# A four-layer kernel of attention and expert layers on one core: the last layer's router one tile closer to its attention, its first scatters ahead of two 1/std, the second layer's shared expert wholly beside its scatters

## The chip, the cores and the metric

The kernel runs on one core of one Trainium2 chip. The metric is the device time of one execution in microseconds. Names: PE is TensorE, PEld its weight load, DVE is VectorE, ACT is ScalarE, POOL is GpSimd, SP is the engine that only issues DMAs.

## What is computed

`x` has 2048 tokens of 128 numbers, the context 4 x 77 tokens of 128. Four layers in sequence, each of them a cross attention and a feed-forward part (the first two and the last of experts), everything in float32:

```python
x = x + jnp.tanh(g_xattn[0]) * _L0_xattn_ref(_layernorm(x, axis=-1), ctx_1024, ...)
x = x + jnp.tanh(g_ffn[0]) * _L0_ffn_ref(_layernorm(x, axis=-1), ...)   # shared expert + 1 of 8 experts per token
...
def _L1_ffn_ref(x_bsD, router_DE, ...):       # the second layer
    scores_aE = x_aD @ router_DE              # 8 experts, the best one is taken, gate = sigmoid
    ...
    shared_aD = jax.nn.silu(x_aD @ ws1_DF) * (x_aD @ ws3_DF) @ ws2_FD       # F = 352
    out_aD = shared_aD + routed_out_EaD.sum(axis=0)
...
def _L3_ffn_ref(x, router_w, ...):            # the last layer
    probs = jax.nn.softmax(xf @ router_w, axis=-1)
    w, idx = lax.top_k(probs, 2)              # 2 of 16 experts, capacity 320 tokens each
    ...
```

## The kernel before

The tokens lie in 16 tiles of 128 (TILES), in four groups of 512 (GROUPS), in SBUF (`x`). Each engine has its own instruction stream, written out by hand; semaphores link them. Layers are numbered 0 to 3 in the code: the second layer is `l == 1`, the last is `l == 3`.

**Second layer, experts.** The phases are ("shared", 1, part 0), ("routed", 1), ("shared", 1, part 1), then the keys of the third layer (`keys_phase2`). `group_range` gives part 0 the groups 0 to 2 and part 1 the group 3. A group is up and gate products on PE (L1075, L1076, three chunks of F = 352), Silu on ACT (L1465), the product with the gate on DVE (L2118), down products on PE (L1094, 24 matmuls) and the addition to x on DVE (L2105). Beside part 0 DVE forms the routing, and POOL issues 16 indirect DMAs (L2438), the scatters of the tokens into `sorted_in`, sorted by expert. SP waits for all of them, loads the sorted tiles (L593), and PE, ACT and DVE run 23 tiles of the routed experts (L1151, L1163, L1173 on PE; the weights are copied by DVE, L2151); SP stores the results (L598). Then POOL gathers them with 16 indirect DMAs (L2304), four for each group of tokens, and DVE adds each group to x (`add_routed`, L1605 to L1610). `keys_phase2` runs meanwhile: PE L711, L725, L737, their copies on DVE (L1660, L1671, L1677) and ACT (L1250, L1253, L1256). SP moves parts of its results within SBUF (L577). In DVE's stream the additions of the four groups stand between these copies; the first tile of the next attention is normalised (L1560) behind the last of them.

**Last layer, attention.** 16 tiles in turn, software-pipelined over the engines: in iteration t ACT copies the transposed probabilities of tile t (L1317), writes the second layer norm of tile t - 4 (L1414, into `keys`, what the router and the experts read), and forms the exponentials of tile t + 1 (L1311, 8 instructions), then copies outT of t - 2 (L1325) and xnT of t + 3 (L1288). PE transposes that layer norm of tile t - LAG, LAG = 5 (L813) together with the probabilities of tile t (L815, before which it stands); ACT copies it behind L1317 (L1320). The router's logits of tile t - 3 are formed in `project(t)` (L859) ahead of the output projection (L862), and DVE copies them (L1805) in `new_x(t)`, before x is updated (L1581) and its mean and variance taken (L1574, L1577). POOL computes for each tile 1/std and -mean/std in three instructions (`tile_rstd`, L2312, L2314, L2317).

**Last layer, router.** The tokens are split in two halves of 8 tiles (HALF). For the first half the choice of experts is spread over the attention: `choice_tops(h, c, ...)` picks expert c for some tiles (L1958 to L1965), `choice_counts` and `choice_ranks` count (L1971, L1972, PE L1030 to L1033, DVE L1978, L1979), `choice_local` and `choice_bases` (L1984, L1990 to L1993) and `choice_places` (L1999 to L2005) end with `pos`, the row to which each token goes, and `pos_ready`. `choices_tail` on PE and `router_phase` on ACT transpose the last tiles (L1047, L1438) and form the last logits (L1052); DVE then does the second half's choice in one piece (L1911 on). POOL issues 16 scatters for the first half (L2446, first choice of tiles 0 to 7, then the second choice), then 16 for the second. SP waits for the first 16, loads (L593), and 16 routed steps of 4 tiles follow; a gather (L2453) and a weighted sum (`combine_phase`) end the kernel. In POOL's stream all 16 `tile_rstd` of the attention precede the first scatter. The order at the end of DVE's attention:

```python
                if l == 3:
                    new_x(TILES - 3, 1)
                    choice_local(0)
...
                scale_out(TILES - 1, 1)
                if l == 3:
                    choice_bases(0)
                    new_x(TILES - 2, 0)
                    choice_places(0, 0)
                new_x(TILES - 1, 1)
```

## Time and profile before

| | |
|---|---|
| Time, median of 3 runs | 873.56 us (870.64 to 876.1) |
| The profiled execution | 870.81 us, its span 869.0 us |
| TensorE clock granted, mean | 0.924 |
| PE busy | 723.1 us (83%), 4940 instructions |
| PEld busy | 597.6 us (69%) |
| DVE busy | 527.3 us (61%) |
| ACT busy | 450.7 us (52%) |
| POOL busy | 426.3 us (49%) |

The span is the time from the first to the last instruction in the trace; the execution's own time is 1.8 us longer. Busy shares are averages over stages that have different limits: a change in one stage is read in that stage.

### The profile page before, as it was taken

Reading aid. Unit: us, or ns where it says so; the run is one execution under the profiler, and the core shown is the slowest. Engines: PE = TensorE matmul, PEld = TensorE weight load, DVE = VectorE, ACT = ScalarE, POOL = GpSimd, SP = SyncE. Lnnn points to the kernel's source line nnn. Section 1 sums busy time; section 2 is a strip of 40 time slices with the busy share of each in tenths; the row PEclk is TensorE's granted clock in tenths of the full one; section 3 lists DMA queues with packets and bytes.
Section 4 is the critical chain, followed back from the end, with each engine's and each line's share of the span. In section 5 each row is a group of like instructions: output and inputs, shape, how many; then the busy total and the mean of one; then the engine's idle time right before and its main releaser. Section 6 shows DMA issues by size and latency. Waiting matters only on the chain.

```text
span 869.0 us, 16212 instructions
## 1 busy us (share of the span) xinstructions
PE 723.1 (83%) x4940; PEld 597.6 (69%) x4941; DVE 527.3 (61%) x1505; ACT 450.7 (52%) x1444; POOL 426.3 (49%) x620
## 2 busy tenths in 40 slices
PE   4899998899975999987899979999895998519930
PEld 3678874699953888865787757777674777419930
DVE  5477764356565999963343677777433677745562
ACT  4467652233353666663343369999732777205520
POOL 2477874479875455517000635666433122473464
PEclk9699999999996999999899989999997999659975
DMA  9971108143270000022111140000430000025641
GB/s 285 253 221 50 49 25 252 52 140 118 86 171 3 2 1 2 2 65 84 49 54 42 55 117 1 2 2 2 122 87 1 1 1 2 16 90 173 179 117 55
DMA packets 91382, 65.85 MB, mean 76 GB/s; under 512 B 21156, under 2 KB 82246, under 8 KB 91318
## 3 DMA queue, kind: packets, MB, share of 16 engines
q1 hardware_dynamic: 81924, 45.31, 18.5%
q0 software_dynamic: 6992, 18.63, 6.4%
q10 hardware_dynamic: 2402, 1.12, 0.5%
q8 instruction: 33, 0.54, 0.2%
q14 instruction: 31, 0.25, 0.1%
HBM read 45.82 MB, written 16.68 MB: 72 GB/s over the span
## 4 chain that ended last, share of the span: by engine, by line
PE 60%; ACT 18%; DVE 9%; POOL 5%; issue 5%; DMA 2%; ACTq 0%; POOLq 0%; DVEq 0%; SPq 0%
PE psum L1163 12%; PE psum L841 7%; PE psum L1173 6%; ACT probs L1311 5%; PE psum L815 5%; PE psum L786 5%; ACT region_c L1311 4%; PE psum L1094 4%; ACT probsT L1317 4%; PE psum L798 3%; PE psum L1075 2%; PE psum L1076 2%; PE psum L1151 2%; PE psum L766 2%; POOL sorted_in L2446 2%
## 5 line engine op out<-in xcount | busy, mean ns | idle before, releaser
L1317 ACT ACTIVATE probsT<-psum 128x640 f32<-128x640 f32 x112 | 88.0, 786 | 52.0 <-PE psum L815 51.7
L2144 DVE TENSOR_TENSOR hid<-hid,psum 96x128 f32<-96x128 f32 (+1 forms) x85 | 40.9, 504 | 87.6 <-ACT hid L1496 87.6
L2312 POOL TENSOR_SCALAR tile_var<-tile_mv 128x1 f32<-128x1 f32 x80 | 17.8, 223 | 144.7 <-DVE tile_mv L1577 144.2
L1163 PE MATMUL psum<-xnT,region_r 128*128 128x128 f32 (+1 forms) x644 | 81.8, 280 | 1.5 <-DVE region_r L2151 1.5
L1163 PEld LDWEIGHTS psum<-xnT,region_r 128*128 128x128 f32 (+1 forms) x644 | 75.9, 190 | 3.1 <-ACT xnT L1491 1.2
L1496 ACT ACTIVATE hid<-psum 96x128 f32<-96x128 f32 (+1 forms) x85 | 35.8, 449 | 77.7 <-PE psum L1163 77.7
L1311 ACT ACTIVATE probs<-psum,row_max 128x77 f32<-128x77 f32 x256 | 72.7, 471 | 4.0 <-DVE row_max L1740 4.0
L2304 POOL DMA_INDIRECT xn_all<-sorted_out,pos x32 | 32.1, 1002 | 75.8 <-DMA sorted_out<-y_out 66.6
L786 PE MATMUL psum<-keys,qT 128*128 128x308 f32 x192 | 63.3, 458 | 1.9 <-DVE qT L1782 0.9
L841 PE MATMUL psum<-region_a,probsT 128*128 128x72 f32 (+1 forms) x480 | 63.2, 280 | 1.6 <-DVE x L1581 1.6
L841 PEld LDWEIGHTS psum<-region_a,probsT 128*128 128x128 f32 x480 | 58.8, 194 | 2.6 <-DVE x L1581 2.5
L815 PE MATMUL psum<-ident,probs 128*128 128x128 f32 x320 | 48.8, 285 | 5.2 <-ACT probs L1303 2.7
L815 PEld LDWEIGHTS psum<-ident,probs 128*128 128x128 f32 x320 | 38.1, 146 | 17.9 <-POOL probs L2399 9.5
L2314 POOL TENSOR_TENSOR rstd<-tile_var,minus_half 128x1 f32<-128x1 f32 x80 | 45.4, 568 | 6.8 <-POOL tile_var L2312 0.2
L2381 POOL TENSOR_TENSOR region_a<-region_c,region_a 128x1232 f32<-128x1232 f32 x16 | 41.3, 2584 | 6.9 <-DVE psum L1748 6.9
L786 PE MATMUL psum<-keys,xnT 128*128 128x308 f32 x128 | 42.1, 456 | 2.8 <-ACT probs L1311 2.5
L1740 DVE TENSOR_REDUCE row_max<-psum 128x8 f32<-128x616 f32 x48 | 38.3, 799 | 10.1 <-PE psum L786 8.9
L2438 POOL DMA_INDIRECT sorted_in<-xn_all,pos x32 | 31.2, 976 | 26.1 <-DVE pos L2083 16.9
L1311 ACT ACTIVATE region_c<-psum,row_max 128x77 f32<-128x77 f32 x128 | 43.7, 604 | 0.0
L786 PEld LDWEIGHTS psum<-keys,qT 128*128 128x128 f32 x192 | 35.6, 205 | 11.6 <-issue 3.9
L1751 DVE TENSOR_REDUCE row_max<-psum 128x8 f32<-128x616 f32 x49 | 39.0, 796 | 7.0 <-PE psum L798 5.9
L2118 DVE TENSOR_TENSOR keys<-keys,psum 128x512 f32<-128x512 f32 (+1 forms) x28 | 19.1, 686 | 39.0 <-ACT keys L1465 39.0
(327 smaller groups left out, 2013.0 us busy)
## 6 DMA issues: line engine op xcount, KB each, us to landing
region_b<-in_L_ffn_up_weights POOLq DMA_DIRECT2D x9, 512.0 KB, 4.2
keys<-in_L_ffn_down_weights POOLq DMA_DIRECT2D x9, 512.0 KB, 4.1
region_a<-in_L_ffn_W SPq DMA_DIRECT2D x2, 2048.0 KB
sorted_in<-y_out SPq DMA_DIRECT2D x2, 2048.0 KB, 11.3
region_a<-sorted_in SPq DMA_DIRECT2D x16, 256.0 KB, 3.2
sorted_out<-region_a SPq DMA_DIRECT2D x16, 256.0 KB, 2.4
xin<-sorted_in SPq DMA_DIRECT2D x46, 64.0 KB, 1.8
sorted_out<-y_out SPq DMA_DIRECT2D x46, 64.0 KB, 1.5
```

The costliest lines, as they stand in the source:

```text
L786: last = mm(o, q[:, :], keys[:, at_k:at_k + UW // 2], start=True, stop=True)
L815: last = tr(psum[:, TRANSPOSED + i * P:TRANSPOSED + (i + 1) * P], P_SLOTS[l][k][:, c:c + P], ident[:, :])
L841: last = mm(bank(OUT, h * w, (h + 1) * w), pT, values[l][:, ds(b * (units * NC * w) + (h * NC + i) * w, w)], start=i == 0, stop=i == NC - 1)
L1163: last = mm(bank(2 * w + k, (i * C + c) * P, (i * C + c + 1) * P, parts=cn), up_now[l][k][:, (2 * i + w) * F + c0:(2 * i + w) * F + c0 + c ...
L1173: last = mm(bank(6, i * D, (i + 1) * D), hid[k][0:cn, (i * C + c) * P:(i * C + c + 1) * P], down_w[l][0:cn, ds(e * (C * D) + c * D, D)], s ...
L1311: last = run(P_SLOTS[l][k][:, i * SK:(i + 1) * SK], bank(2 * (k % 2) + i // 4, (i % 4) * SK, (i % 4 + 1) * SK), ACT.Exp, bias=row_max[k][: ...
L1317: last = run(probsT[k][:, :], psum[:, TRANSPOSED:TRANSPOSED + TW], ACT.Copy)
L1740: nc.vector.tensor_reduce(row_max[p][:, :].rearrange("p (a h) -> p a h", a=2), src, AX.X, ALU.max, negate=True)\
L1751: nc.vector.reduce_max(row_max[p][:, :].rearrange("p (a h) -> p a h", a=2), src, AX.X).then_inc(s["row_max_done"], 1)
L2144: last = tt(hid[k][0:parts, a:b], hid[k][0:parts, a:b], bank(2 + k, a, b, parts=parts), ALU.mult)
L2314: tt(rstd[:, ds(t, 1)], tile_var[k][:, :], minus_half[:, 0:1], ALU.pow).then_inc(s["rstd_ready"], 1)
L2381: tt(bias1_masked[t % 2].rearrange("p (h k) -> p h k", k=SK), bias1[:, q * 2 * UW:(q + 1) * 2 * UW].rearrange("p (h k) -> p h k", k=SK), m ...
```

## The change

It has two parts. In the second layer `group_range` gives part 0 all four groups; part 1 has none left, and only the gather. In the last layer everything of the router comes one tile earlier in the attention: LAG is 4, the logits belong to tile t - 2, the first half's counting is called one tile (in places two) earlier, and `choice_local` and `choice_bases` stand in the iteration of tile 15, `choice_places(0, 0)` behind `new_x(13)`. ACT writes the second layer norm of tile t - 3 at the end of iteration t in place of that of t - 4 behind the first copy, and PE transposes it behind the probabilities. On POOL the last two `tile_rstd` (tiles 14 and 15) stand behind the second and the fifth scatter.

```diff
-        def group_range(kind, part):
+        def group_range(kind, part, l):
...
-            return range(0, GROUPS - 1) if part == 0 else range(GROUPS - 1, GROUPS)
+            first = GROUPS if l == 1 else GROUPS - 1
+            return range(0, first) if part == 0 else range(first, GROUPS)
...
-        LAG = {0: 4, 1: 4, 3: 5}
+        LAG = {0: 4, 1: 4, 3: 4}
@@ PE, transpose_probs
+                    if streamed and l < 3:
+                        second_norm(t - LAG[l])
                     for i, c in enumerate(CHUNKS):
                         last = tr(psum[:, TRANSPOSED + i * P:TRANSPOSED + (i + 1) * P], P_SLOTS[l][k][:, c:c + P], ident[:, :])
+                    if streamed and l == 3:
+                        last = second_norm(t - LAG[l])
                     last.then_inc(s["probsT_psum"], 1)
@@ PE, project
-                        if 3 <= t < TILES - 2:
-                            if t == 3:
+                        if 2 <= t < TILES - 2:
+                            if t == 2:
                                 pe.wait_ge(s["router_in"], ROUTER_IN[3])
                             pe.wait_ge(s["probsT_sbuf"], z["probsT_sbuf"] + t + 3)
-                            mm(bank(OUT, 136, 152), xnT_of[3][:, (t - 3) * P:(t - 2) * P], router_w[:, :], start=True, stop=True)
-                        if t in (TILES - 4, TILES - 3):
-                            ranks(0, t - (TILES - 4))
+                            mm(bank(OUT, 136, 152), xnT_of[3][:, (t - 2) * P:(t - 1) * P], router_w[:, :], start=True, stop=True)
+                        if t in (TILES - 5, TILES - 4):
+                            ranks(0, t - (TILES - 5))
@@ ACT, attention of the last layer
                             probs_copy(t, 0, k)
-                            if exists(t - 4, TILES):
-                                second_norm(l, t - 4, z)
                             if exists(t + 1, TILES):
                                 exps(t + 1, 0, 1 - k)
                             if exists(t - 2, TILES):
                                 out_copy(t - 2)
                             if exists(t + 3, TILES):
                                 normalised(t + 3, 1 - k)
+                            if exists(t - 3, TILES):
+                                second_norm(l, t - 3, z)
@@ DVE, attention of the last layer
-                            if t in (TILES - 7, TILES - 6):
-                                choice_tops(0, t - (TILES - 7), 0, HALF // 2)
+                            if t in (TILES - 8, TILES - 7):
+                                choice_tops(0, t - (TILES - 8), 0, HALF // 2)
+                            if t == TILES - 4:
+                                choice_tops(0, 0, HALF // 2, HALF)
                             if t == TILES - 3:
-                                choice_tops(0, 0, HALF // 2, HALF)
-                            if t == TILES - 2:
                                 choice_counts(0, 0)
                                 choice_tops(0, 1, HALF // 2, HALF)
+                            if t == TILES - 2:
+                                choice_counts(0, 1)
                             if t == TILES - 1:
-                                choice_counts(0, 1)
+                                choice_local(0)
+                                choice_bases(0)
...
                     new_x(TILES - 3, 1)
-                    choice_local(0)
+                    choice_places(0, 0)
...
                 if l == 3:
-                    choice_bases(0)
                     new_x(TILES - 2, 0)
-                    choice_places(0, 0)
                 new_x(TILES - 1, 1)
@@ POOL
-                    for i in range(TILES // 2):
+                    for i in range(TILES // 2 - (l == 3)):
                         body(i)
...
+                                if (h, c, t) in ((0, 0, 2), (0, 0, 5)):
+                                    last_tile = TILES - 2 + (t == 5)
+                                    tile_rstd(last_tile, last_tile % 2, in_attention, in_attention)
                                 pool.indirect_dma_start(sorted_in[h], bass.IndirectOffsetOnAxis(ap=pos[c][:, t:t + 1], axis=0),
```

The tail of the router (`choices_tail`, `router_phase`) has four tiles left in place of five.

First place, PE, end of the second layer's part 0 and the start of the routed experts. Before (L1076 is an up product, L1094 the down products of a group, L1151 the first transposes of the routed experts):

```order
L1076 MATMUL psum<-region_a,region_b 128x512
L1094 MATMUL psum<-region_b,keys 128x128 x12
L1075 MATMUL psum<-region_a,region_b 96x512
L1076 MATMUL psum<-region_a,region_b 96x512
L1094 MATMUL psum<-region_b,keys 128x128 x12
L1151 MATMUL psum<-ident,xin 128x128 x2
```

After (L1081 and L1082 are the up and gate products, L1100 the down products, L1159 the transposes):

```order
L1081 MATMUL psum<-region_a,region_b 96x512
L1082 MATMUL psum<-region_a,region_b 96x512
L1081 MATMUL psum<-region_a,region_b 128x512
L1082 MATMUL psum<-region_a,region_b 128x512
L1081 MATMUL psum<-region_a,region_b 128x512
L1082 MATMUL psum<-region_a,region_b 128x512
L1100 MATMUL psum<-region_b,keys 128x128 x12
L1081 MATMUL psum<-region_a,region_b 96x512
L1082 MATMUL psum<-region_a,region_b 96x512
L1100 MATMUL psum<-region_b,keys 128x128 x12
L1159 MATMUL psum<-ident,xin 128x128 x2
```

A whole group, six up and gate products and a set of down products, now stands ahead of the first routed transposes; it has left its place ahead of the keys of the third layer.

Second place, ACT, two iterations of the last layer's attention (`keys` is the second layer norm, `region_c` its transposed copy). Before:

```order
L1317 ACTIVATE probsT<-psum 128x640
L1320 ACTIVATE region_c<-psum 128x128
L1414 ACTIVATE keys<-x,minus_mean,rstd 128x128
L1311 ACTIVATE probs<-psum,row_max 128x77 x8
L1325 ACTIVATE outT<-psum 128x128
L1288 ACTIVATE xnT<-psum 128x128
L1317 ACTIVATE probsT<-psum 128x640
```

After:

```order
L1325 ACTIVATE probsT<-psum 128x640
L1328 ACTIVATE region_c<-psum 128x128
L1319 ACTIVATE probs<-psum,row_max 128x77 x8
L1333 ACTIVATE outT<-psum 128x128
L1296 ACTIVATE xnT<-psum 128x128
L1420 ACTIVATE keys<-x,minus_mean,rstd 128x128
L1325 ACTIVATE probsT<-psum 128x640
```

The layer norm has moved from ahead of the exponentials to behind the copy of xnT, the last thing before the next tile's probabilities.

Third place, POOL, from the last tiles of the attention to the scatters. Before:

```order
L2317 TENSOR_SCALAR minus_mean<-tile_mv,rstd 128x1
L2312 TENSOR_SCALAR tile_var<-tile_mv 128x1
L2314 TENSOR_TENSOR rstd<-tile_var,minus_half 128x1
L2317 TENSOR_SCALAR minus_mean<-tile_mv,rstd 128x1
L2446 DMA sorted_in<-keys,pos 4096x128 x32
```

After:

```order
L2325 TENSOR_SCALAR minus_mean<-tile_mv,rstd 128x1
L2458 DMA sorted_in<-keys,pos 4096x128 x2
L2320 TENSOR_SCALAR tile_var<-tile_mv 128x1
L2322 TENSOR_TENSOR rstd<-tile_var,minus_half 128x1
L2325 TENSOR_SCALAR minus_mean<-tile_mv,rstd 128x1
L2458 DMA sorted_in<-keys,pos 4096x128 x3
L2320 TENSOR_SCALAR tile_var<-tile_mv 128x1
L2322 TENSOR_TENSOR rstd<-tile_var,minus_half 128x1
L2325 TENSOR_SCALAR minus_mean<-tile_mv,rstd 128x1
L2458 DMA sorted_in<-keys,pos 4096x128 x27
```

Two sets of three small instructions have gone behind the second and the fifth of the 32 scatters.

## Rows read from the trace of the kernel before

**Rows 1.** The page: its part 4, the chain that ended last, by engine.
```profile
PE 60%; ACT 18%; DVE 9%; POOL 5%; issue 5%; DMA 2%; ACTq 0%; POOLq 0%; DVEq 0%; SPq 0%
```

**Rows 2.** Stretches: us; PE, PEld, DVE, ACT, POOL busy us (count), PE clock, DMA share.
```profile
409.00:416.00 7.00, 0.36 (x3) 0.18 (x1) 1.80 (x3) 0.00 (x0) 3.00 (x3) 0.75 0.18 56
474.00:483.00 9.00, 7.60 (x35) 4.44 (x34) 2.06 (x3) 1.89 (x4) 5.56 (x6) 1.00 0.16 46
488.53:504.37 15.84, 15.84 (x161) 13.63 (x161) 12.87 (x41) 8.78 (x17) 7.97 (x8) 1.00 0.22 60
688.00:716.00 28.00, 25.42 (x182) 21.51 (x180) 20.41 (x84) 20.61 (x78) 6.33 (x18) 1.00 0.01 2
743.82:744.68 0.86, 0.86 (x6) 0.86 (x5) 0.77 (x4) 0.00 (x0) 0.58 (x2) 0.50 0.00 0
746.42:747.78 1.36, 0.98 (x3) 0.61 (x3) 1.24 (x5) 0.85 (x4) 0.00 (x0) 0.50 0.00 0
```

**Rows 3.** Timeline, second layer, around the start of its routed experts: start, us, engine, line.
```profile
406.21 2.94 PE L1094 MATMUL psum<-region_b,keys 128*128 128x128 f32 x24 [1.40 <-DVE keys L2118]
...
415.80 0.45 PE L1151 MATMUL psum<-ident,xin 128*128 128x128 f32 x1 [6.64 <-DMA xin<-sorted_in]
...
416.95 2.68 PE L1163 MATMUL psum<-xnT,region_r 128*128 128x128 f32 x12
```

**Rows 4.** Timeline, second layer, from the end of its routed experts to the third layer.
```profile
473.62 1.02 PE L1075 MATMUL psum<-region_a,region_b 128*128 128x512 f32 x2
...
483.12 8.46 PE L711 MATMUL psum<-ctxT,region_a 128*128 128x308 f32 x32
...
495.39 0.94 POOL L2304 DMA_INDIRECT xn_all<-sorted_out,pos  x1 [0.31 <-issue]
...
504.37 0.74 DVE L1605 SCALAR_TENSOR_TENSOR x<-xn_all,tanh_g,x 128x512 f32<-128x512 f32 x1
...
509.24 0.59 DVE L1560 TENSOR_SCALAR xin<-x,mean_var,rstd 128x127 f32<-128x127 f32 x2
```

**Rows 5.** DMA issues between 474 and 500 us: line, kind, count, KB, median us to landing.
```profile
xn_all<-sorted_out,pos POOLq DMA_INDIRECT x16, 2.5
```

**Rows 6.** DMA issues between 236 and 262 us (the first layer's gathers).
```profile
region_c<-rel_dram SPq DMA_DIRECT2D x4, 616.0 KB, 9.0
xn_all<-sorted_out,pos POOLq DMA_INDIRECT x16, 4.9
```

**Rows 7.** Timeline, last layer's attention, one tile in the middle.
```profile
706.38 0.70 ACT L1317 ACTIVATE probsT<-psum 128x640 f32<-128x640 f32 x1 [0.83 <-PE psum L815]
...
707.14 0.49 ACT L1414 ACTIVATE keys<-x,minus_mean,rstd 128x128 f32<-128x128 f32 x1
...
707.52 1.83 ACT L1311 ACTIVATE probs<-psum,row_max 128x77 f32<-128x77 f32 x8
...
709.57 0.33 PE L760 MATMUL psum<-ident,xin 128*128 128x128 f32 x1 [0.47 <-ACT outT L1325]
...
711.05 0.70 ACT L1317 ACTIVATE probsT<-psum 128x640 f32<-128x640 f32 x1 [0.83 <-PE psum L815]
```

**Rows 8.** Timeline, VectorE, last layer's attention, the first early pick of an expert.
```profile
713.36 0.21 DVE L1959 TENSOR_REDUCE rm_m<-region_r 128x4 f32<-128x64 f32 x1
...
714.83 0.79 DVE L1740 TENSOR_REDUCE row_max<-psum 128x8 f32<-128x616 f32 x1
```

**Rows 9.** Timeline, last layer, from its attention to the first half's last scatter.
```profile
749.76 0.20 DVE L2005 CAST pos<-rm_pf 128x8 int32<-128x8 f32 x1
...
752.56 1.12 POOL L2446 DMA_INDIRECT sorted_in<-keys,pos  x1 [0.48 <-issue]
...
764.57 0.17 DVE L2005 CAST pos<-rm_pf 128x8 int32<-128x8 f32 x1
...
771.78 0.96 POOL L2446 DMA_INDIRECT sorted_in<-keys,pos  x1 [0.31 <-issue]
```

**Rows 10.** The instructions of line 2438, the second layer's scatters and the first's.
```profile
DMA to landing us min/median/max: 2.2/2.2/6.5
```

More of the change, by code:

```diff
@@ L319, in flamingo_kernel @@
             if kind in ("shared", "dense"):
-                groups = len(group_range(kind, part))
+                groups = len(group_range(kind, part, l))
                 jobs = groups * len(chunks(FFN[l]["F"]))
@@ L1061, in shared_steps @@
                 C = len(cs)
-                groups = group_range(kind, part)
+                groups = group_range(kind, part, l)
                 def up(g, c):
@@ L1099, in shared_phase @@
             def shared_phase(kind, part, l, z):
+                groups = group_range(kind, part, l)
+                if not groups:
+                    return
                 up, down = shared_steps(kind, part, l, z)
-                groups = group_range(kind, part)
                 if kind == "shared" and part == 0:
@@ L1430, in router_phase @@
                 if l == 3:
-                    for a, b in ((TILES - 5, TILES - 2), (TILES - 2, TILES)):
-                        done = a > TILES - 5
+                    for a, b in ((TILES - 4, TILES - 2), (TILES - 2, TILES)):
+                        done = a > TILES - 4
                         if done:
@@ L1449, in shared_phase @@
                 C = len(cs)
-                groups = group_range(kind, part)
+                groups = group_range(kind, part, l)
                 tail = kind == "shared" and part == 0
@@ L2094, in shared_phase @@
                 C = len(cs)
-                groups = group_range(kind, part)
+                groups = group_range(kind, part, l)
                 def new_x(g):
```

34 lines of the change are left out of this document (17 added, 17 removed).

## The prediction

> **What bounds the kernel now.** The chain that ended last says which engine carries the end: PE 60%, ACT 18%, DVE 9%, POOL 5% of the span of 869.0 us [rows 1]. That is a mean over stages, so I read the two stages touched. In the timeline around the second layer's scatters PE's last shared products start at 406.21 and take 2.94 us, then it waits 6.64 us for the first sorted tile, until 415.80 [rows 3]; the stretch from 409 to 416 shows PE busy for 0.36 of 7 us and a mean granted clock of 0.75, between the two levels [rows 2]. So PE has a hole there. Behind the routed experts the last group runs alone on PE, from 473.62 to the first keys product at 483.12: 9.50 us [rows 4].
>
> In the last layer's attention one tile takes 711.05 - 706.38 = 4.67 us. ACT writes the layer norm at 707.14 and starts the exponentials at 707.52, PE waits for ACT's outT until 709.57 (0.47 us), ACT waits 0.83 us for PE's transposes [rows 7]: the loop goes through ACT and PE, and the norm, 0.38 us start to start, stands in it while 0.83 us are empty a little later. DVE is busy for 20.41 of 28 us, PE for 25.42 [rows 2]. At the end POOL is the last link: the first half's positions are written at 749.76, the first scatter starts at 752.56, the 16th at 771.78 (1.281 us apart), and only then may the sorted rows be loaded [rows 9]. The routed experts and the gathers behind that keep their length, so what these three places give, the kernel gains.
>
> **Second layer, start of the routed experts.** The moved group needs 9.50 us alone; PE is busy in 7.60 of 9.00 us there [rows 2], so woven among other groups, with no waits, I estimate 9.50 x 7.60 / 9.00 = 8.0 us. PE then ends about 409.15 + 8.0 = 417.1. The transposes that started at 415.80 come 1.3 us later. DVE's update of x and two weight copies, 1.80 us in all [rows 2], follow: the first weights are there after some 1.3 us, at 418.4, so the first products start there and not at 416.95. But those took 2.68 us for 12 [rows 3], at a clock just raised from idle; PE now arrives busy, and a step of 12 needs half of that, 1.3 to 1.5. 416.95 + 2.68 = 419.63 becomes about 419.8: a loss of 0.2, between 0 and 1.5 us.
>
> **Second layer, its end.** PE is free 9.5 us earlier for the keys products. The gathers are not: the 16th is issued at 495.39 and lands 2.5 us later [rows 4, 5], at 497.9. The last addition to x, now at 504.37, can follow then if DVE is done with the work ahead of it. From the first addition (488.53) to the last (504.37) PE is busy all the time and DVE for 12.87 of 15.84 us [rows 2]: PE set the pace there, and its work now comes 9.5 us earlier. The first addition needs the fourth gather, issued twelve places of 1.3 us before the last, so landed by 482.3; 482.3 and 12.87, with some waiting for later gathers and for PE, is 495.2 to 497.5. So the last addition comes at 498.1, when its gather is there, 6.3 us earlier, and the 4.87 us from there to the normalisation at 509.24 [rows 4] stay. Bounds: the keys' work hidden not at all gives 0, all of the group 9.5. Net of the 0.2 above: 6.1 us; I take 5.9. What is late next is the gather itself, POOL's issue.
>
> Beside the last gathers SP will now copy the finished parts of the keys (L577); before, this began only with the last gather. In the first layer, where four copies of 616 KB run beside them, gathers take 4.9 us and not 2.5 [rows 6, 5]. The Trainium skill (DMA: Bandwidth & Descriptors, SWDGE vs HWDGE vs iDMA) says that queues of both kinds end in the same engines, which alternate between them, and this speaks against the change: if it holds here as in the first layer, the last gathers land 2.4 us later and the part gives 3.5 in place of 5.9. No row shows these copies beside more than the last gather, and they are smaller than 616 KB.
>
> **Last layer, attention.** Removed from the loop: 0.38 us per tile. For the norm to be hidden it must be ready before PE's last transpose; it starts 0.15 us or so behind xnT's copy and its 0.49 us end within the 0.83. From tile 5 to tile 15 are ten periods: 3.8 us. PE's spare time falls from 0.47 to 0.09 us. DVE is busy 20.41 / 28 x 4.67 = 3.40 us of a tile and would have 0.89 left in 4.29. A pick of experts costs 714.83 - 713.36 = 1.47 us [rows 8] and now hides in 1.27 spare with little delay; four of them (tiles 8, 9, 12, 13), the last with 0.4 us of counting, stick out by 0.6 each, less 0.1 each that PE spares: -1.8 us. Streaming starts one tile earlier, one more transpose and copy: -0.1. I take +2.0, bounds -0.5 (DVE binds wherever it has more) and +3.8.
>
> **Last layer, tail.** `choice_local` (0.77 us) and `choice_bases` (1.24) [rows 2] now stand before the update of tile 13 instead of behind it; DVE had waited there for the projection, so they delay it by an estimated 0.4 us. The projection of tile 13 no longer has the counting matmuls ahead of it. Positions: local starts right behind tile 13's statistics at 743.82, that update began 0.8 us earlier, at 743.0. It becomes 743.4. From an update to the positions are 749.96 - 747.78 = 2.2 us, so `pos` is ready at 745.6 and the first scatter, 0.5 behind it, starts at 746.05: 6.5 us earlier. Then two sets of `tile_rstd` go between the scatters. Nothing shows a POOL instruction straight behind a scatter. From below a set costs its three instructions, about 1.1; from above 2.6, the time between `pos` (749.96) and the first scatter, in which POOL ended one set and did another [rows 9]. I take 1.7: 3.4 for two. Do their statistics wait? Tile 14's are there at about 748.5, as POOL comes to it; tile 15's about 1 us later, the queue reaches it at 754. So the 16th scatter moves by 6.5 - 3.4 = 3.1 us, between 1.3 and 4.3.
>
> What waits behind: tile 15's norm leaves POOL at about 755.2 and not 752.1, and with it the second half's positions, now at 764.57 [rows 9], move to 767.7. The 17th scatter is then due at 769.9. It is close, but 2 us spare. The experts' numbers and first weights, which SP's load hides today, move by the same 3 us and still come before the first products.
>
> **Sum.** 5.9 + 2.0 + 3.1 = 11.0 us. From the profiled execution, 870.81 (span 869.0 and 1.8 around it), that is 859.8. That execution lies 2.75 below the median of 873.56, so I put the median at 873.56 - 11.0 = 862.6 us, 1.3% less.
>
> **Rivals.**
> 1. The attention gets no shorter. DVE at 20.41 of 28 us and PE at 25.42 are both near their own limit once ACT is relieved; the picks make DVE the bound. For it: PE's spare 0.47 us against a saving of 0.38. Against it: outside four tiles DVE has 0.9 spare. It gives 9.0 to 8 us: 864.6 to 865.6.
> 2. The second layer's end is held by the gathers and DVE's stream. DVE's work from 482.3 on is dense; if every copy waits a little for PE or for a gather with landing 4.9 us, 5.9 becomes 1 to 3.5. Total 6.1 to 8.6, middle 7.2: 866.4. Against it: the gathers have 6.4 us to spare (497.9 against 504.37).
> 3. The POOL queue keeps less than I think: sets of 2.6 us, and the second half's chain meeting the 17th scatter and the experts' weights. Tail 1, total 8.5 or less, with DVE's delays 7: 866.6.
> 4. Slower: a POOL instruction behind an indirect DMA waits until its transfers have landed. Place: the two sets among the scatters. Price: 1.7 and the landing, 2.2 us by the median, 6.5 at most [rows 10], twice. With the median that is 7.8 in place of 3.4, 4.4 off the gain: still faster. It decides from 7.2 us for a set, (11.0 + 3.4) / 2; with 6.5 a set is 8.2, in all 16.4 - 14.4 = 2 us slower: 875.6. Against it: a scatter starts 0.31 us behind the one before, with that one in flight.
>
> **How the numbers follow.** Forecast 48% (gain 9 to 13: 860.6 to 864.6), rival 1 22%, rival 2 15%, rival 3 10%, rival 4 5%. A measurement of this kernel tells about 1%, 8.7 us, from no change. Faster by more takes the forecast and half of rival 1 (its price lies on the line): 0.59. Same: the rest of rival 1 and rivals 2 and 3, 0.36. Slower: 0.05. The range leaves out the slower case and a little on each side: from 857 (bounds of 9.5 - 0.2, 2.0 and 4.3, a gain of 15.6, with part of the runs' spread) to 869.5.
>
> **What the changed profile would show.** Right: between the second layer's shared experts and the first routed transposes PE waits under 1 us, and the first 12 products take under 1.6; no shared products behind the routed experts, and the last L1605 of that layer under 30 us behind the first gather's issue but within 1 us of the last gather's landing; a tile of the last attention 4.3 us apart on ACT's probabilities, with DVE's idle gone in the tiles with picks; the first scatter some 2.5 us after the last tile's attention products begin; two gaps of about 2 us in the scatters. Wrong: a tile still 4.6 us, with ACT waiting for PE's L813; gaps of 5 us or more on POOL; the last gather landing in 5 us; or DVE's second-half positions later than the 17th scatter.

## The result and the profile after

The changed kernel takes 862.35 us (median of four runs, 857.73 to 866.67), the kernel before beside it 874.66 us (four runs, 870.64 to 876.1). The ratio is 0.9877, with a 95% interval from 0.9844 to 0.991. The prediction was 862.6 us, 1.3% less.

The profiled execution has a span of 855.9 us where before had 869.0: 13.1 us less. Not all of it belongs to the change. I measured both traces from fixed points. The column "predicted" is that of the prediction's sum.

```
stretch                                               before   after   gain  predicted
start to the second layer's second shared down step   400.25   397.05   3.20   none: the code there is the same
from there to the third layer's normalisation         108.99   103.23   5.76   5.9
from there to the last layer's first row maximum      160.82   162.35  -1.53   none
from there to the copy of tile 15's probabilities      68.98    68.05   0.93   2.0
from there to the 16th scatter                         32.74    29.21   3.53   3.1
from there to the routed experts' first transposes      6.00     5.37   0.63   none
from there to the end                                  91.22    90.64   0.58   none
```

So the change is worth about 10 us in this pair of traces, and 3.2 us are the spread between two executions of the same code.

The chain that ended last, by engine, has hardly moved [rows 1]:

```profile
PE 59%; ACT 17%; DVE 9%; POOL 6%; issue 5%; DMA 3%; ACTq 0%; POOLq 0%; DVEq 0%; SPq 0%
```

The timeline of TensorE around the start of the second layer's routed experts, against [rows 3]:

```profile
404.88 2.84 PE L1100 MATMUL psum<-region_b,keys 128*128 128x128 f32 x24
...
410.84 2.94 PE L1100 MATMUL psum<-region_b,keys 128*128 128x128 f32 x24 [1.40 <-DVE keys L2125]
413.62 0.27 PE L1159 MATMUL psum<-ident,xin 128*128 128x128 f32 x1
...
415.25 1.57 PE L1171 MATMUL psum<-xnT,region_r 128*128 128x128 f32 x12 [0.60 <-DVE region_r L2159]
...
416.76 1.49 PE L1171 MATMUL psum<-xnT,region_r 128*128 128x128 f32 x12
```

The 6.64 us of waiting for the first sorted tile are gone: the fourth group's down step (410.84) ends as the first transposes start. The first products wait 0.60 us for the weights that VectorE copies. Put 3.2 us later, to stand beside the trace of before, they start at 418.45; the prediction had 418.4. Twelve of them take 1.57 us where the kernel before needed 2.68: the granted clock is 1.00 in them (415.25 to 416.76), and was 0.54 before (416.95 to 419.63), where TensorE came out of the wait. The second step begins 0.39 us later than before did (predicted 0.2).

The end of that layer, from the timelines of POOL and VectorE, against [rows 4], and the landing of the gathers, against [rows 5]:

```profile
473.51 0.99 POOL L2312 DMA_INDIRECT xn_all<-sorted_out,pos  x1 [64.34 <-DMA sorted_out<-y_out]
...
492.83 0.94 POOL L2312 DMA_INDIRECT xn_all<-sorted_out,pos  x1 [0.30 <-issue]
```
```profile
495.39 0.75 DVE L1611 SCALAR_TENSOR_TENSOR x<-xn_all,tanh_g,x 128x512 f32<-128x512 f32 x1 [0.94 <-DMA xn_all<-sorted_out,pos]
...
500.28 0.60 DVE L1566 TENSOR_SCALAR xin<-x,mean_var,rstd 128x127 f32<-128x127 f32 x2
```
```profile
xn_all<-sorted_out,pos POOLq DMA_INDIRECT x16, 2.6
```

The last addition stood 8.98 us behind the 16th gather's issue. Now it stands 2.56 us behind, and its line names the gather as what it waited for: what is late next is the gather, as predicted. The copies on SP run beside the last gathers (17 of them between 484.42 and 500.28 us), and these still land in 2.6 us.

The last layer's attention is read from the copies of the transposed probabilities, one per tile, against [rows 7]. These are tiles 8 to 15:

```profile
698.12 0.70 ACT L1325 ACTIVATE probsT<-psum 128x640 f32<-128x640 f32 x1 [0.45 <-PE psum L815]
702.40 0.70 ACT L1325 ACTIVATE probsT<-psum 128x640 f32<-128x640 f32 x1 [0.45 <-PE psum L815]
706.98 0.70 ACT L1325 ACTIVATE probsT<-psum 128x640 f32<-128x640 f32 x1 [0.44 <-PE psum L815]
711.97 0.70 ACT L1325 ACTIVATE probsT<-psum 128x640 f32<-128x640 f32 x1 [0.45 <-PE psum L815]
...
725.15 0.70 ACT L1325 ACTIVATE probsT<-psum 128x640 f32<-128x640 f32 x1 [1.47 <-PE psum L815]
730.68 0.70 ACT L1325 ACTIVATE probsT<-psum 128x640 f32<-128x640 f32 x1 [1.51 <-PE psum L815]
```

A tile takes 4.29 us (698.12 to 702.40), as predicted. ACT's wait for the transposes has fallen from 0.83 to 0.45 us: the norm went into it. But the steps behind a pick take longer: 4.58, 4.99, then 4.61 and 5.53 us. Before, these four were 4.59 to 4.73.

The scatters, from POOL's timeline, against [rows 9]:

```profile
738.08 1.12 POOL L2458 DMA_INDIRECT sorted_in<-keys,pos  x1 [0.77 <-DVE pos L2012]
739.50 0.97 POOL L2458 DMA_INDIRECT sorted_in<-keys,pos  x1 [0.30 <-issue]
740.55 0.23 POOL L2320 TENSOR_SCALAR tile_var<-tile_mv 128x1 f32<-128x1 f32 x1
740.86 0.57 POOL L2322 TENSOR_TENSOR rstd<-tile_var,minus_half 128x1 f32<-128x1 f32 x1
741.53 0.27 POOL L2325 TENSOR_SCALAR minus_mean<-tile_mv,rstd 128x1 f32<-128x1 f32 x1
741.96 1.07 POOL L2458 DMA_INDIRECT sorted_in<-keys,pos  x1 [0.17 <-issue]
...
759.89 0.96 POOL L2458 DMA_INDIRECT sorted_in<-keys,pos  x1 [0.31 <-issue]
```
```profile
737.05 0.19 DVE L2012 CAST pos<-rm_pf 128x8 int32<-128x8 f32 x1
...
759.38 0.18 DVE L2012 CAST pos<-rm_pf 128x8 int32<-128x8 f32 x1
```

The first line waits only for the positions. A set of three instructions starts 0.08 us behind a scatter, whose transfers are still under way, and the next scatter 0.16 us behind the set: the gap is 2.46 us where others are 1.27, so a set costs 1.19. The second half's positions (759.38) come 1.8 us ahead of the 17th scatter (761.15).

### The profile page after: what moved, and what is told of

Same layout as the page of the kernel before. It is cut to its first block, busy times and chain, and to the rows that moved or that the text cites. A ratio compares the mean times of both kernels' runs of the same rounds, so it can differ in the third digit from the quotient of the medians.

```text
span 855.9 us, 16213 instructions
## 1 busy us (share of the span) xinstructions
PE 715.2 (84%) x4940; PEld 593.0 (69%) x4941; DVE 528.2 (62%) x1506; ACT 451.3 (53%) x1445; POOL 425.9 (50%) x620
## 4 chain that ended last, share of the span: by engine, by line
PE 59%; ACT 17%; DVE 9%; POOL 6%; issue 5%; DMA 3%; ACTq 0%; POOLq 0%; DVEq 0%; SPq 0%
PE psum L1171 12%; PE psum L847 8%; PE psum L1181 6%; ACT probs L1319 5%; PE psum L819 5%; PE psum L787 5%; PE psum L1100 5%; ACT region_c L1319 4%; ACT probsT L1325 4%; PE psum L1081 3%; PE psum L1082 3%; PE psum L799 3%; PE psum L1159 2%; PE psum L767 2%; POOL sorted_in L2458 2%
## 5 line engine op out<-in xcount | busy, mean ns | idle before, releaser
L1325 ACT ACTIVATE probsT<-psum 128x640 f32<-128x640 f32 x112 | 83.6, 746 | 48.3 <-PE psum L819 40.4
L1319 ACT ACTIVATE probs<-psum,row_max 128x77 f32<-128x77 f32 x256 | 70.6, 406 | 4.4 <-DVE row_max L1746 4.4
L847 PE MATMUL psum<-region_b,probsT 128*128 128x72 f32 x320 | 41.8, 279 | 0.0
```

The source lines that it names most:

```text
L847: last = mm(bank(OUT, h * w, (h + 1) * w), pT, values[l][:, ds(b * (units * NC * w) + (h * NC + i) * w, w)], start=i == 0, stop=i == NC - 1)
L1319: last = run(P_SLOTS[l][k][:, i * SK:(i + 1) * SK], bank(2 * (k % 2) + i // 4, (i % 4) * SK, (i % 4 + 1) * SK), ACT.Exp, bias=row_max[k][: ...
L1325: last = run(probsT[k][:, :], psum[:, TRANSPOSED:TRANSPOSED + TW], ACT.Copy)
```

## The experiments

Distances below are measured inside the traces from fixed points, since single executions of one code differ by some 3 us before they come to a changed line.

### One part of the change at a time

The kernel before with the second layer's part:

```diff
-            return range(0, GROUPS - 1) if part == 0 else range(GROUPS - 1, GROUPS)
+            first = GROUPS if l == 1 else GROUPS - 1
+            return range(0, first) if part == 0 else range(first, GROUPS)
```

> The kernel before, with only the second layer's fourth shared group moved ahead of its routed tiles. My theory (terms a and b of the prediction): the first routed products begin within 0.4 us of where they begin in the kernel before, measured from the start of the shared phase's last down-products of group 1; the last addition to x starts about 2.6 us after the issue of the 16th gather, and normalising starts 5 to 6 us earlier than before (504.37 to 509.24 us there); nothing changes in the last layer. Time 5 to 6 us under the kernel before, ratio 0.993 to 0.995. Rival (the whole change gained 12 us by its median, more than the sum of terms read from its trace, 10): this part is worth 8 us or more, ratio 0.991 or less. Other rival (the gathers land late beside the copies on SP): 3.5 us or less, ratio 0.996 or more.

The changed kernel with that part taken back:

```diff
-            first = GROUPS if l == 1 else GROUPS - 1
+            first = GROUPS - 1
```

> The changed kernel with the fourth shared group of the second layer back beside the gathers; the last layer as changed. My theory (terms c and d): from the last layer's first row maximum to its 16th scatter 97.3 us where the kernel before has 101.7 (the same distance as in the changed kernel), time 4 to 5 us under the kernel before, ratio 0.994 to 0.9955. If both parts add up, the two ratios below 1 of this and of the second layer alone sum to that of the whole change (1.23 per cent, with its interval 0.9 to 1.56). Rival (the parts are not independent, the last layer gains only because the second layer ends earlier or the other way round): this one is within 1 us of before.

Measured: second layer alone 0.9935 (0.9914 to 0.9956), last layer alone 0.996 (0.9939 to 0.9981). Together 1.05%, 9.2 us, against 1.23% for the whole change: within their intervals the parts add up, and 8 us for the first alone is refuted. The last addition came 2.61 us behind the 16th gather's issue, so late gathers are refuted too. But the normalisation stood only 4.3 us nearer to the second shared down step than before, not 5.8. Of the 1.5 us missing, 0.4 are in the issue of the gathers and 1.0 behind the last addition (5.89 us in place of 4.89), where eight keys products (L738) took 2.42 us at a granted clock of 0.5 (1.2 GHz), and 1.31 at 1.0 (2.4 GHz) in the changed kernel. TensorE's timelines, of second_layer_alone and of the changed kernel:

```profile
504.38 2.42 PE L738 MATMUL psum<-region_c,region_a 64*128 64x308 f32 x8 [2.46 <-DVE keys L1680]
```
```profile
497.91 1.31 PE L738 MATMUL psum<-region_c,region_a 64*128 64x308 f32 x8 [2.36 <-DVE keys L1683]
```

In the last layer the 16th scatter stood 99.2 us behind the first row maximum, not 97.3. The step from tile 0 to tile 1 took 4.61 us and not 3.31. These stretches of last_layer_alone and of the changed kernel, at the same tiles, show why (us; busy PE, PEld, DVE, ACT, POOL; PE's granted clock; DMA share and GB/s):

```profile
673.00:678.00 5.00, 4.09 (x16) 3.20 (x16) 1.83 (x5) 3.09 (x11) 0.00 (x0) 0.66 0.00 0
```
```profile
666.00:671.00 5.00, 4.10 (x31) 3.50 (x30) 2.61 (x8) 4.24 (x16) 0.00 (x0) 1.00 0.00 0
```

TensorE is busy as long in both but does half as many matmuls (16 against 31), at a mean clock of 0.66 against 1.00. From tile 15's copy to the first scatter both take 7.40 us. So 1.6 us of the 1.9 are the clock (the step from 1 to 2 is 0.28 longer as well); the other 0.3 are in the sets on POOL, one of which lengthened its gap by 1.53 us here.

### The order on POOL

```diff
-                    for i in range(TILES // 2 - (l == 3)):
+                    for i in range(TILES // 2):
...
-                                if (h, c, t) in ((0, 0, 2), (0, 0, 5)):
-                                    last_tile = TILES - 2 + (t == 5)
-                                    tile_rstd(last_tile, last_tile % 2, in_attention, in_attention)
```

> The changed kernel with the last two 1/std of the last layer back ahead of all scatters on POOL. My theory (term d): the first scatter then waits for the statistics of tile 15 and its three instructions; in the changed kernel's profile the statistics end at 741.1 us and three instructions take 1.2, so the first scatter starts at about 742.4 in place of 738.08 us, the two gaps of 1.2 us between scatters go, and the 16th starts at about 761.4 in place of 759.9: 1.5 us later, the time 1.5 us longer than the changed kernel's. Rival (positions of the second half, not the 16th scatter, set the end): the second half's positions come up to 4 us earlier than in the changed kernel, the time is 1 to 2 us shorter. Other rival (the scatters' order on POOL is hidden by the transfers): no difference.

Measured: ratio 0.9907 (0.9883 to 0.9931). VectorE's and POOL's timelines of this kernel:

```profile
741.85 0.18 DVE L1583 BATCH_NORM_AGGREGATE tile_mv<-tile_bn 128x2 f32<-128x6 f32 x1
...
740.71 0.22 POOL L2320 TENSOR_SCALAR tile_var<-tile_mv 128x1 f32<-128x1 f32 x1 [2.34 <-DVE tile_mv L1583]
...
742.11 0.22 POOL L2320 TENSOR_SCALAR tile_var<-tile_mv 128x1 f32<-128x1 f32 x1
...
743.83 1.12 POOL L2454 DMA_INDIRECT sorted_in<-keys,pos  x1 [0.47 <-issue]
```

The first set goes with tile 14's statistics, and only the second stands behind those of tile 15 (741.85), as I had reckoned. What I had left out are the 0.47 us from the set's end to the first scatter. It comes 4.7 us later behind tile 15's copy (12.09 against 7.40), the gaps behind it are 1.26 to 1.43 us, and the 16th scatter is 2.1 us later, not 1.5. The order on POOL gained 2.1 us. It is also what makes the earlier choice worth its while: here the first half's positions are ready 6.37 us behind tile 15's copy, as in the changed kernel (before: 10.72), and yet the first scatter comes only 1.4 us sooner than before. The second half's positions came 24.1 us behind tile 15's copy in place of 28.7, and nothing came of that: its chain is not the bound.

The last two sets as one, over two columns and behind the third scatter:

```diff
+                pool.wait_ge(s["mean_var_done"], z["mean_var_done"] + b)
+                nc.gpsimd.tensor_scalar(var_eps[:, a:b], mv[:, :, 1], EPS, None, ALU.add).then_inc(s["var_ready"], 2)
...
+                tt(rstd[:, a:b], var_eps[:, a:b], minus_half[:, a:b], ALU.pow).then_inc(s["rstd_ready"], 2)
...
+                                if (h, c, t) == (0, 0, 3):
+                                    pair_rstd(TILES - 2, TILES, in_attention)
```

> The changed kernel with the last two 1/std done as one group of four POOL instructions over two columns, behind the third scatter, in place of two groups of three behind the second and the fifth. My theory (term d: what the groups take on POOL stands in the chain of the scatters): the two gaps of 2.44 us between scatters, 1.2 us over the others each, become one of 1.6 to 1.9 us over the others; the 16th scatter comes 0.5 to 0.8 us earlier after the first, and so does the end. The second half's positions come up to 2 us earlier, which changes nothing, as they are ready 1.8 us before the 17th scatter now. Rival (the scatters are held by the queue's own 1.26 us and POOL's instructions fit between them where none waits): no change.

Measured: 0.9863 (0.9839 to 0.9887), which can't be told from the changed kernel. From the first to the 16th scatter it took 22.0 us against 21.8:

```profile
745.08 0.23 POOL L2332 TENSOR_SCALAR var_eps<-mean_var 128x2 f32<-128x2 f32 x1
745.46 1.21 POOL L2334 TENSOR_TENSOR rstd<-var_eps,minus_half 128x2 f32<-128x2 f32 x1
746.75 0.19 POOL L2336 TENSOR_TENSOR minus_mean<-mean_var,rstd 128x2 f32<-128x2 f32 x1
747.10 0.26 POOL L2337 TENSOR_SCALAR minus_mean<-minus_mean 128x2 f32<-128x2 f32 x1 [0.16 <-POOL minus_mean L2336]
747.78 1.08 POOL L2468 DMA_INDIRECT sorted_in<-keys,pos  x1 [0.42 <-issue]
```

The power over two columns takes 1.21 us, over one 0.57, and the fourth instruction and its hand-overs eat the rest: 2.47 us for the group against 2.38 for two sets. My size was wrong, and both the expected gain and the rival's reason fall: the group stands in the chain at its full length.

### The loop of the last attention

The kernel before with the two orders alone that hide the norm (ACT's norm of tile t - 4 behind the turn's other work, TensorE's transpose of it behind the probabilities):

```diff
                             probs_copy(t, 0, k)
-                            if exists(t - 4, TILES):
-                                second_norm(l, t - 4, z)
                             if exists(t + 1, TILES):
                                 exps(t + 1, 0, 1 - k)
...
+                            if exists(t - 4, TILES):
+                                second_norm(l, t - 4, z)
```

> The kernel before with only two orders changed in the last attention: ACT does the second norm at the end of a tile's turn (still of the tile four back) and PE transposes its result behind the probabilities, not ahead of them. My theory (term c): this order alone makes the tile's period 4.29 us where it was 4.67; with ten such periods and the picks on DVE taking back up to 2.5 of the 3.8 us, the distance from the copy of tile 0's transposed probabilities to that of tile 15 is 162 to 164 us where the kernel before has 165.5, and the time is 1.5 to 3.5 us under the kernel before. Rival (the shorter period comes from what moved on DVE and PE, the router's product one tile closer): the period stays 4.6 to 4.7, the time that of the kernel before.

Measured: the steady step is 4.29 us, and tile 0 to tile 15 takes 62.48 us against 65.46: the order alone makes the loop shorter, by 3.0 us, and the rival falls. Yet the ratio is 0.9985 (0.9961 to 1.0009). Behind tile 15 the first scatter came after 16.04 us and not after 13.52. TensorE's timeline (tile 13's and tile 14's ten products with the values) and two stretches:

```profile
736.73 1.43 PE L846 MATMUL psum<-region_a,probsT 128*128 128x136 f32 x10 [0.54 <-DVE x L1586]
...
741.61 2.63 PE L846 MATMUL psum<-region_a,probsT 128*128 128x136 f32 x10 [1.06 <-DVE x L1586]
```
```profile
732.00:741.00 9.00, 7.14 (x53) 5.79 (x52) 6.96 (x33) 6.69 (x25) 2.11 (x6) 1.00 0.01 3
741.00:747.00 6.00, 4.33 (x19) 3.65 (x19) 2.54 (x15) 1.11 (x4) 1.05 (x3) 0.55 0.00 1
```

The granted clock fell from 1.0 to 0.5 as tile 14's products began. They took 2.63 us; the kernel before has 1.43 for them:

```profile
739.34 1.43 PE L841 MATMUL psum<-region_a,probsT 128*128 128x136 f32 x10 [0.34 <-DVE x L1581]
```

To try this, I put matmuls of no use onto TensorE at tiles 13 and 14:

```diff
                     u = t * units + h
+                    for _ in range(FILL.get(t, 0) if l == 3 else 0):
+                        mm(bank(OUT, 312, 376), ident[:, :], ident[:, 0:64], start=True, stop=True)
```

> The kernel of the run norm_last_alone with matmuls of no use (the identity by 64 of its columns, into PSUM columns that nothing reads) put on TensorE where it waits for VectorE near the end of the last attention: 4 ahead of tile 13's products with the values, 8 ahead of tile 14's. My theory (that run won 3.0 us in the loop and gave 2.5 back behind tile 15 because TensorE's granted clock fell from 1.0 to 0.5 at 741.4 us there, where the kernel before keeps it 1.6 us longer behind its tile 15 and so has tile 14's ten products in 1.43 and not 2.63 us): with less idle time the clock stays at 1.0 through tile 14, from tile 15's copy to the first scatter it takes 13.5 to 14 us in place of 16.0, and the whole is 2.5 to 3.5 us under the kernel before. Rival (the time was given back to VectorE's chain of picks and positions, not to the clock): the distance stays at 15.5 to 16.5 us whatever the clock, the time within 1 us of norm_last_alone's.

Measured: 1.0017 (0.9994 to 1.004), no gain. The fill came behind TensorE's wait for x and not into it, so that 0.9 and 1.8 us of it (start to start) stood on the path:

```profile
738.60 2.00 PE L828 MATMUL psum<-ident 128*128 128x64 f32 x16 [1.09 <-DVE x L1589]
740.43 1.38 PE L849 MATMUL psum<-region_a,probsT 128*128 128x136 f32 x10
```

The stretch from tile 14's products to tile 15's:

```profile
740.43:744.48 4.05, 2.50 (x21) 2.00 (x20) 1.78 (x9) 0.66 (x2) 0.09 (x1) 0.99 0.00 0
```

But the clock did stay at 1.0 up to tile 15's products (744.48). Tile 14's took 1.38 us in place of 2.63, and from their start to tile 15's it took 4.05 us, as in the kernel before (4.10), where norm_last_alone has 5.72. From tile 15's copy to the first scatter it took 16.24 us, as the rival said, but 1.8 of it are the fill. So of the 2.5 us that norm_last_alone gave back behind that copy, 1.6 are the clock. Another 0.7 are VectorE's: tile 14's products wait for x and start 1.03 us behind the copy, where the kernel before has 0.30. As a remedy the edit was badly placed.

Two more picks on VectorE:

```diff
+                            if t in (TILES - 6, TILES - 5):
+                                choice_tops(0, 0, 0, HALF // 2)
```

> The changed kernel with the first pick of the first four tiles (six VectorE instructions, 1.5 us) done twice more, at the end of tile 10's and of tile 11's turn in the last attention; the results are the same. My theory (a pick costs the loop what it takes beyond the idle time that VectorE has in a turn, about 1 us of the 4.29): in the changed kernel the picks at tiles 8 and 9 lengthened the steps from 9 to 10 and from 10 to 11 by 0.29 and 0.70 us; two more behind them lengthen the steps from 11 to 12 and from 12 to 13 by 0.5 to 0.8 each, so that tile 0 to tile 15 takes 65.7 to 66.1 us where the changed kernel takes 64.5, and the whole 1.2 to 1.6 us more. Rival (VectorE is the bound of every turn): 1.5 us each, 67.6. Rival (the loop runs by ScalarE and TensorE and the picks are hidden, the longer steps having another cause): 64.5.

The repeated pick reads logits from which the first choice has already been masked, so this kernel's routes are not the reference's; the instructions are the same. Measured: the steps from tile 11 on are 4.85, 4.81 and 4.85 us and then 5.53, where the changed kernel has 4.28, 4.29, 4.61 and 5.53; tile 0 to tile 15 takes 65.87 us against 64.53. Two picks cost 1.3 us, 0.67 each, within the expectation, and both rivals (1.5 each, nothing) fall.

The picks in halves:

```diff
-                            if t in (TILES - 8, TILES - 7):
-                                choice_tops(0, t - (TILES - 8), 0, HALF // 2)
+                            if t in range(TILES - 8, TILES - 4):
+                                choice_tops(0, (t - (TILES - 8)) // 2, 0, HALF // 2, (t % 2,))
```

> The changed kernel with the two picks of the first four tiles cut in two halves each (three and three, four and two instructions), one half at the end of each of the turns 8 to 11 in place of a whole pick at 8 and at 9. Each half takes 0.5 to 1.0 us, within VectorE's idle time of a turn. My theory: the steps from 9 to 10 and from 10 to 11 go back from 4.58 and 4.99 us to 4.29 and at most 4.4, none becomes longer, tile 0 to tile 15 takes 63.5 to 63.7 us where the changed kernel takes 64.5, the first scatter and the end come 0.8 to 1.0 us earlier. Rival (what lengthens the steps is that any instruction stands between VectorE's normalising and its row maximum, not how long it takes): four steps longer by 0.3 each, no gain.

Measured: the two long steps went back to 4.30 and 4.29 us, the expected 1.0 us. And the step from 14 to 15 went from 5.53 to 7.60, so that tile 0 to 15 took 65.70 us: longer than in the changed kernel. The ratio, 0.9869 (0.9841 to 0.9896), can't be told from it. TensorE's timeline (tile 12's and tile 13's products), and two stretches:

```profile
722.85 1.43 PE L847 MATMUL psum<-region_a,probsT 128*128 128x136 f32 x10 [0.27 <-DVE x L1587]
...
728.44 2.46 PE L847 MATMUL psum<-region_a,probsT 128*128 128x136 f32 x10 [1.71 <-DVE x L1587]
```
```profile
722.00:728.00 6.00, 4.47 (x34) 3.71 (x32) 5.39 (x24) 4.35 (x16) 1.06 (x3) 1.00 0.00 1
729.00:735.00 6.00, 5.54 (x28) 5.11 (x27) 2.23 (x12) 1.80 (x7) 1.41 (x5) 0.50 0.00 1
```

The changed kernel waits the same 1.71 us for x at this place, and its clock stays at 1.0:

```profile
726.83 1.43 PE L847 MATMUL psum<-region_a,probsT 128*128 128x136 f32 x10 [1.71 <-DVE x L1587]
```

From these products to tile 15's copy it takes 3.85 us, and 5.93 us in picks_split: 2.08 us more, all of what the step is longer, at a mean clock of 0.52. The clock fell here, and again in the next kernel, which has the same edit:

> Both edits together: the picks of the first four tiles in halves, and the last two 1/std as one group behind the third scatter. If they stand on one chain (loop, then first positions, then 16 scatters) the gains add: 16th scatter 1.3 to 1.8 us earlier than in the changed kernel, measured from the last layer's first row maximum (97.3 us there, 95.5 to 96.0 here), and the whole 1.3 to 1.8 us under it, some 861 us or a ratio of 0.985 to 0.987 to the kernel before. Rival (one hides the other, as the second half's positions or TensorE's clock decide): no more than the better of the two.

Measured: 0.9884 (0.9855 to 0.9912); the step from 14 to 15 is 7.52 us, the 16th scatter 98.75 us behind the first row maximum. The gains did not add; the clock took more than the halves gave. A fill of 12 such matmuls at tiles 13 and 15 was to keep it up:

> The kernel of the run picks_split with 12 such matmuls ahead of tile 13's products with the values, where TensorE waits 1.7 us for x, and 12 ahead of tile 15's. My theory: the 1.0 us won there by cutting the picks was taken back, and 1.1 more, by the clock, which fell at 728.8 us for 7 us (tile 13's ten products took 2.46 in place of 1.43 us); with the fill the clock stays at 1.0, the step from 14 to 15 goes from 7.60 back to 5.5, tile 0 to tile 15 takes 63.5 us, and the whole is 1.0 us under the changed kernel's time to 2.0 us under picks_split's. Rival (cutting the picks makes VectorE late for tile 14 by itself): the step stays near 7.5.

Measured: 0.9994 (0.9974 to 1.0014). The fill again stood behind the wait, took 4.83 us, and the clock fell 0.7 us after it had begun; the step from 14 to 15 is 11.31 us. It kept nothing and decides nothing about the rival.

### The clock in the wait for the scatters

```diff
                 for c in range(2):
                     ranks(1, c)
+                for _ in range(44):
+                    mm(bank(OUT, 312, 376), ident[:, :], ident[:, 0:64], start=True, stop=True)
```

> The changed kernel with 44 such matmuls on TensorE behind the last ranks of the second half, where it waits 9.7 us for the scatters to land. In the changed kernel the clock is 0.5 there and the first transposes of the routed part take 1.09 us twice and the first sixteen products 2.95 us, where the later ones take 1.79. My theory: with the fill the clock is at 1.0 when the first tile comes, the transposes take about 0.55, the products 1.8, and the end comes 1.5 to 2.2 us earlier, measured from the 16th scatter (96.0 us there). Rival (the clock falls again in the rest of the wait, or the end hangs on transfers alone): no change. Other rival (the fill takes longer than the wait): the first transposes come later by what is left over.

Measured: 0.9984 (0.9966 to 1.0001), 1.1% behind the changed kernel. TensorE's timeline:

```profile
758.18 19.01 PE L1066 MATMUL psum<-ident 128*128 128x64 f32 x88
776.98 1.06 PE L1164 MATMUL psum<-ident,region_a 128*128 128x128 f32 x4
...
779.70 3.62 PE L1176 MATMUL psum<-region_a 128*128 128x128 f32 x16
```
```profile
758.00:777.00 19.00, 19.00 (x93) 19.00 (x93) 8.92 (x34) 0.00 (x0) 14.43 (x16) 0.50 0.22 77
784.00:788.00 4.00, 4.00 (x38) 4.00 (x38) 3.01 (x9) 2.28 (x4) 0.01 (x1) 1.00 0.27 85
```

The second rival came about: 44 matmuls are 88 instructions of 0.216 us, 19.0 us in a wait of 9.7, and the first transposes came 14.3 us behind the 16th scatter, not 5.4. And the matmuls didn't do what they were for: TensorE was busy for all of 19 us and the clock stayed at 0.5. It rose 4.2 us into the routed products, at 783.9 us.

> The changed kernel with the picks of the first four tiles in halves and both fills. If both theories hold, the gains add: 2.5 to 3.2 us under the changed kernel, 859 to 860 us or 0.983 to 0.985 of the kernel before. Rival (either fill does nothing): what the other gives, 1.0 to 2.0 us.

Measured: 1.0091 (1.0058 to 1.0123), the sum of both losses. None of these versions beats the changed kernel by more than the measurement tells.

## Why the prediction was right, and where it was not

- **The total.** 862.6 against 862.35 us is closer than the reasons earn: that is luck. The sum was 11.0. Its three terms came to 5.8, 0.9 and 3.5, 10.2 us, the third layer took 1.5 back, and the parts run alone gave 9.2. The traces give 9.9 behind the first changed line, but 1.2 of this lie behind the 16th scatter, and from there to the end the four kernels with the attention's old picks took 95.5 to 97.3 us, those with the new ones and no fill in the wait 96.0 to 96.9: no gain that can be told from spread. The rest of the 12.3 us between the medians is spread too, as in this pair of traces the 3.2 us ahead of the change.
- **Second layer, start.** Right: the moved group costs TensorE 7.8 us (predicted 8.0), the first products start where predicted, the loss is 0.4 (0.2 predicted).
- **Second layer, end.** Right: 5.76 against 5.9 us, bounded by the last gather's landing. Rival 2 did not come about. The rule of the Trainium skill (DMA: Bandwidth & Descriptors, SWDGE vs HWDGE vs iDMA) on queues that share engines cost next to nothing here: 2.6 us to landing beside SP's copies, 2.5 before. The row taken from this kernel was right against the one from the first layer's 616 KB copies.
- **What I left out.** Behind it the third layer's first tiles lost 1.5 us. The two kernels, 14 us from the normalisation on:

```profile
509.24:523.24 14.00, 10.20 (x32) 6.38 (x33) 7.32 (x19) 9.70 (x51) 2.62 (x3) 0.76 0.47 130
```
```profile
500.28:514.28 14.00, 10.36 (x24) 6.54 (x24) 6.44 (x16) 8.40 (x42) 2.14 (x3) 0.52 0.42 117
```

  The clock is 0.52 and not 0.76, and 24 matmuls are done where 32 were. The eighth copy of transposed probabilities (there are two a tile) comes 34.33 us behind the normalisation and not 32.83; from there on both kernels take 12.5 us for four copies. From the normalisation to the last layer it took 161.7 to 162.4 us in all ten kernels with the second layer's part, and 160.8 to 160.9 in three of four without it. The fourth, norm_last_alone, has the code of before there and took 162.4 us all the same, with the clock falling early as well. So the loss came with the part each time, but not with it alone; whether the missing work of the moved group is what lets the clock fall earlier was not tried and stays open.
- **Attention.** The mechanism was right (4.29 us a tile; norm_last_alone shows that the order alone does it), the size too high: 0.9 against 2.0, within the bounds. The step that failed is the 1.8 us for the picks (four times 0.6 less 0.1 would have been 2.0). The four steps behind them stick out by 0.29, 0.70, 0.32 and 1.24, 2.55 in all, and the last, with a pick, counts, ranks and x on VectorE while TensorE waits 1.71 us, cost twice the 0.6 I gave each. Another 0.4 went in the steps from tile 3 to 4 and 4 to 5, 4.09 and 4.39 in place of 3.78 and 4.28 us, where I had 0.1 for streaming a tile earlier. Rival 1 was half right.
- **Tail.** 3.5 against 3.1 us: the first scatter came 6.1 us earlier behind tile 15's copy, the sets cost 1.2 each and not 1.7. The run rstd_first gives 2.1 of it to the order on POOL and 1.4 to the earlier choice.
- **Rivals 3 and 4.** The second half's positions were 1.8 us early (predicted 2), and a POOL instruction does not wait for the landing of the scatter before it: the set starts 0.08 us behind its end, 1.05 us behind its start, and these scatters need 2.2 us or more from issue to landing.

## What to carry to other kernels

A stretch of work moved into a hole is worth what the next-late thing leaves of it; here the landing of the last gather could be read from rows of the kernel before, and it held within 0.2 us. Fit what fills another engine's idle time to that idle time, tile by tile: a pick of 1.5 us in about 0.9 us of room costs 0.67. And before counting on a gain of 1 or 2 us beside TensorE waits, look at its granted clock in the stretches behind: in picks_split and split_and_pair it took back more than the halves had won, and in norm_last_alone half of the 3.0 us.

## What the runs showed that I had not expected

- With 1.0 us of delay taken out two tiles earlier, the clock fell at tile 13, in all four kernels with that edit, and came back some 7 us later. The changed kernel has the same instructions on TensorE there and the same wait of 1.71 us, and kept its clock at 1.0.
- In wait_fill TensorE worked for 19 us without a gap, on matmuls of no use, and the clock stayed at 0.5; in split_fill it fell from 1.0 shortly after such work had begun. Idle time alone does not tell where the clock falls in these traces.
- A float32 matmul of 64 columns is two instructions of 0.125 us at a clock of 1.0 and 0.216 us at 0.5.
- The same POOL power over two columns took 1.21 us in pair_rstd and 0.73 us in split_and_pair; the group lengthened its gap by 2.5 and 2.6 us all the same.
